# Layer 0's weights rounded on GpSimd beside two attention loops, and more products of ones in five gaps

## The diff under test

Six operations on each 128 x 512 weight went through VectorE; now VectorE does the first (the mask of the exponents) for all three weights within the first loop, and GpSimd does the rest, the first weight in the first loop and the other two in the second. A fused multiply-add of VectorE becomes a multiply once and an add and a subtract, so GpSimd has six operations a weight, 18 in all. The second loop has no generator any more. The counts of `keep_busy` grow: 8 to 20 in the first block, 5 to 9 at the start of a layer norm with transposes, 10 to 17 behind the statistics of an affine stage, none to 16 in a layer norm without transposes, and 12 to 24 behind the transposes of the rounded weights.

```diff
@@ -399,10 +400,10 @@
                 @block.tensor
                 def _(pe):
                     if transposes:
-                        keep_busy(1 if measured_already else 5)
+                        keep_busy(1 if measured_already else 9)
                         for i in range(len(stages)):
                             pe.wait_ge(measured.sem, measured.at(i + 1))
-                            keep_busy(10 if stages[i][2] else 3 if i == len(stages) - 1 else 8)
+                            keep_busy(17 if stages[i][2] else 3 if i == len(stages) - 1 else 8)
                         if constants:
                             pe.wait_ge(consts_loaded.sem, consts_loaded.at(0))
                         for t in range(NT):
@@ -411,6 +412,8 @@
                             if t % 2:
                                 last.then_inc(*transposed.up())
                         keep_busy(3)
+                    else:
+                        keep_busy(16)
 
                 @block.scalar
                 def _(act):
@@ -1443,7 +1446,7 @@
             @block.tensor
             def _(pe):
                 pe.wait_ge(ones_set.sem, ones_set.at(1))
-                keep_busy(8)
+                keep_busy(20)
 
             @block.gpsimd
             def _(pool):
@@ -1504,9 +1507,11 @@
                 cross.pad(pool, keys=True)
                 pool.wait_ge(cross.padded.sem, cross.padded.at(4))
                 reduce_measures(pool)
+                pool.wait_ge(weights_scaled.sem, weights_scaled.at(3))
+                round_weights(pool, (0,))
             narrow_attention(own, causal=True, between=quantise_weights, sync=load_stacks, keys_too=True,
                              pool=pad_and_measure, skip=3)
-            narrow_attention(cross, add=True, between=lambda dve: round_weights(dve, (1, 2)), skip=14, fill=1)
+            narrow_attention(cross, add=True, pool=lambda pool: round_weights(pool, (1, 2)), fill=1)
             with together() as block:
                 @block.vector
                 def _(dve):
@@ -1581,6 +1586,20 @@
                 last = nc.vector.tensor_tensor(by_block(dst)[:, mine, :], by_block(src),
                                                r2[:, mine].unsqueeze(2).broadcast_to([P, each, BLOCK]), MUL)
             go(last)
+
+        def round_blocks_on_gpsimd(pool, dst, t, first):
+
+            blocks = dst.shape[1] // BLOCK
+            dq = block_scales[:, first:first + blocks]
+
+            def go(ins):
+                chain(pool, pool_step, ins)
+            go(nc.gpsimd.tensor_scalar(t, t, 1.0, 4.0, MAX, MIN))
+            go(nc.gpsimd.tensor_scalar(t, t, ROUNDER, None, MUL))
+            go(nc.gpsimd.tensor_tensor(dst, t, dst, ADD))
+            go(nc.gpsimd.tensor_tensor(dst, dst, t, SUB))
+            go(nc.gpsimd.tensor_scalar(dst, dst, FP4_MAX, -FP4_MAX, MIN, MAX))
+            go(nc.gpsimd.tensor_tensor(by_block(dst), by_block(dst), dq.unsqueeze(2).broadcast_to([P, blocks, BLOCK]), MUL))
 
         def round_blocks(dve, dst, t, first=0):
 
@@ -1635,14 +1654,17 @@
             chain(dve, dve_step, nc.vector.tensor_scalar(qscale[:, 0:3], qscale[:, 0:3], FP8_MAX * FP4_MAX, None, MUL))
             yield
             yield from scale_blocks(dve, quantised_weights, [w(n) for n in weight_names], qscale[:, :])
-            yield
-            yield from round_weights(dve, (0,))
-
-        def round_weights(dve, which):
+            bits = mybir.dt.int32
+            for i in range(3):
+                yield
+                mine = slice(512 * i, 512 * (i + 1))
+                nc.vector.tensor_scalar(weights_scratch[:, mine].bitcast(bits), quantised_weights[:, mine].bitcast(bits),
+                                        0x7F800000, None, ALU.bitwise_and).then_inc(*weights_scaled.up())
+
+        def round_weights(pool, which):
             for i in which:
                 mine = slice(512 * i, 512 * (i + 1))
-                yield from round_blocks(dve, quantised_weights[:, mine], weights_scratch[:, mine], 32 * i)
-                yield
+                round_blocks_on_gpsimd(pool, quantised_weights[:, mine], weights_scratch[:, mine], 32 * i)
 
         def reduce_measures(pool):
             pool.wait_ge(measured.sem, measured.at(1))
@@ -1679,7 +1701,7 @@
 
             products([turned(wq[:, i, :], wqT[i], "act") for i in range(3)],
                      vector_first=lambda dve: quantise(dve, xq, [xn[:, :, :].rearrange("p t c -> p (t c)")], w("s_in"),
-                                                       big_k[:, 512:1024]), fill=12)
+                                                       big_k[:, 512:1024]), fill=24)
             products([turned(xq, xqT, "dve")], fill=3)
             hid = big_q[:, 0:2048]
             sg = big_q[:, 2048:4096]
```

More of the change, by code:

```diff
@@ L172, in flamingo @@
         measured = signal("measured")
+        weights_scaled = signal("weights_scaled")
         normed = signal("normed")
```

## What the kernel has to compute

```python
x = x + jnp.tanh(g_xattn[0]) * _L0_xattn_ref(_layernorm(x, axis=-1), ctx_512, ...)
x = x + jnp.tanh(g_ffn[0]) * _L0_ffn_ref(_layernorm(x, axis=-1), ...)
...
def fake_quant_nvfp4(x, global_scale):
    xb = x.reshape(sh[:-1] + (sh[-1] // BLOCK, BLOCK))
    amax = jnp.max(jnp.abs(xb), axis=-1, keepdims=True)
    sc = jnp.clip(amax / FP4_MAX * global_scale, 0.0, FP8_MAX)
    sc8 = sc.astype(jnp.float8_e4m3fn).astype(jnp.float32)
    dq = sc8 / global_scale
    safe_dq = jnp.where(dq == 0.0, 1.0, dq)
    a = jnp.clip(jnp.abs(xb) / safe_dq, 0.0, FP4_MAX)
    q = jnp.sign(xb) * _FP4_VALS[jnp.digitize(a, _FP4_MIDS)]
    return (q * dq).reshape(sh)

def nvfp4_linear(x, w, s_in):
    s_w = fp4_global_scale(w)
    xq = fake_quant_nvfp4(x, s_in)
    wq = fake_quant_nvfp4(w, s_w)
    return jnp.einsum('bsh,oh->bso', xq, wq)
```

## Where the time went without the edit

| | |
|---|---|
| time, median of 3 runs | 939.97 us (936.95 to 949.55) |
| the profiled execution: time, span | 937.66 us, 935.9 us |
| busy: TensorE, VectorE, ScalarE, GpSimd | 844.4 (90%), 551.7 (59%), 429.2 (46%), 206.9 us (22%) |
| mean granted clock of TensorE | 0.985 of full speed |
| first attention loop of layer 0 | about 24 to 74.6 us |
| second attention loop of layer 0 | about 75 to 143 us |
| layer norm ahead of layer 0's feed-forward | 149.0 to 152.0 us |
| products of ones (128 x 512 bf16) | 398, 112.7 us busy |

### Its profile

One profiled execution on the slowest core, in us unless ns is written; L12 is line 12 of the kernel. 1 busy time (PEld: TensorE's weight loads), 2 busy tenths in 40 slices (PEclk: granted clock), 3 DMA queues, 4 the chain that ended last, 5 costly groups with the idle time before them and its releaser, 6 DMA issues. The chain is left out here.

```text
span 935.9 us, 16243 instructions
## 1 busy us (share of the span) xinstructions
PE 844.4 (90%) x6238; PEld 485.2 (52%) x6244; DVE 551.7 (59%) x1290; ACT 429.2 (46%) x671; POOL 206.9 (22%) x269
## 2 busy tenths in 40 slices
PE   7778896979997999979999999999798997899898
PEld 3452343344664466553474566666354764244577
DVE  4687866863876678556225667765483215684413
ACT  4354682523553356547314444442385342377442
POOL 6300000000860299500000266564002200000000
PEclk9899999998999999999999999999999999999999
DMA  5760004041000000022005000000420410600000
GB/s 171 184 112 1 2 1 169 1 167 58 1 2 0 1 2 2 1 60 78 2 1 218 15 1 1 2 1 2 130 42 1 73 33 1 251 1 2 1 1 12
DMA packets 10956, 42.20 MB, mean 45 GB/s; under 512 B 2176, under 2 KB 6720, under 8 KB 9536
## 3 DMA queue, kind: packets, MB, share of 16 engines
q1 hardware_dynamic: 10540, 39.89, 15.0%
q10 hardware_dynamic: 340, 1.28, 0.4%
HBM read 36.97 MB, written 4.19 MB: 44 GB/s over the span
## 5 line engine op out<-in xcount | busy, mean ns | idle before, releaser
L317 PE MATMUL ps<-arena 32*128 32x256 f32 (+5 forms) x1472 | 237.8, 393 | 15.6 <-DVE negmax L777 6.3
L317 PEld LDWEIGHTS ps<-arena 32*128 32x128 f32 (+2 forms) x1472 | 157.0, 159 | 67.2 <-DVE negmax L777 27.8
L777 DVE TENSOR_REDUCE negmax<-ps 128x1 f32<-128x512 f32 (+2 forms) x192 | 119.4, 663 | 34.4 <-PE ps L317 32.6
L317 PE MATMUL ps<-onesb 128*128 128x512 bf16 x398 | 112.7, 394 | 24.4 <-PEq L105 10.1
L1295 DVE TENSOR_REDUCE row_max<-ps 128x1 f32<-128x512 f32 (+1 forms) x160 | 105.4, 686 | 48.7 <-PE ps L317 48.1
L1268 ACT ACTIVATE probs<-ps 128x512 f32<-128x512 f32 x140 | 79.9, 597 | 105.4 <-PE ps L317 105.2
L759 ACT ACTIVATE probs<-ps 128x1024 f32<-128x1024 f32 x96 | 94.2, 984 | 45.0 <-PE ps L317 44.3
L317 PE MATMUL ps<-xnT,weights_odd 128*128 128x512 f32 x160 | 73.7, 593 | 2.2 <-PEq L105 1.4
L317 PEld LDWEIGHTS ps<-onesb 128*128 128x128 bf16 x398 | 36.4, 101 | 71.6 <-issue 28.5
L2031 ACT ACTIVATE probs<-ps,weights_odd 128x512 f32<-128x512 f32 x64 | 44.0, 687 | 58.7 <-PE ps L317 58.6
L2079 DVE SCALAR_TENSOR_TENSOR yT<-ps,prob,yT 128x128 f32<-128x128 f32 x64 | 22.5, 351 | 74.3 <-PE ps L317 74.3
(11 more groups left out here) (281 smaller groups left out, 1205.1 us busy)
## 6 DMA issues: line engine op xcount, KB each, us to landing
weights_odd<-in_w_L1f SPq DMA_DIRECT2D x1, 5120.0 KB, 15.3
weights_odd<-in_w_L2f SPq DMA_DIRECT2D x1, 4954.0 KB, 14.6
weights_odd<-in_w_L3f SPq DMA_DIRECT2D x1, 4180.0 KB, 14.0
weights_even<-in_w_L1x SPq DMA_DIRECT2D x1, 3594.0 KB, 11.8
arena<-q_scratch SPq DMA_DIRECT2D x24, 96.0 KB
arena<-context_q_scratch SPq DMA_DIRECT2D x23, 96.0 KB
context_k_scratch<-yT SPq DMA_DIRECT2D x4, 384.0 KB, 3.5
weights_even<-in_w_L2x SPq DMA_DIRECT2D x1, 1056.0 KB, 8.1
```

The costliest lines, as they stand in the source:

```text
L317: return nc.tensor.matmul(out, lhsT, rhs, start=start, stop=stop, skip_group_check=skip)
L777: nc.vector.tensor_reduce(negmax[:, chunk % 2, t, j:j + per_bank], ps[:, n % 2, :].rearrange("p (a k) -> p a k", k=Lk)[:, :, 0:keys], AX, MAX,
```

## Timing with the edit

The kernel needs nearly the same time, 0.38% less.

The changed kernel took 936.45 us (median of 20 runs, 932.3 to 940.83) beside 940.21 us for the kernel before (20 runs, 935.24 to 949.55). The ratio is 0.9962 with a 95% interval of 0.9945 to 0.998: faster by 0.4%, 3.6 us of 940.2. The profiled execution has a span of 933.7 us, 2.2 us less than the one before; the two executions had different clocks: the mean granted clock, as a share of full speed, was 0.985 before and 0.993 after. Over 29 timed runs of the kernel before it averaged 0.978 and only one run was above 0.985; over the 20 runs of the changed kernel it averaged 0.989. So the trace before is a lucky one, and the two traces differ by less than the times do.

The account below looks back on a forecast made before the run. VectorE and TensorE were taken to bound the two loops. The sum -4.6 - 0.8 + 0.7 + 2.9 - 3.0 - 0.6 + 0.5 + 1.0 + 0.4 = -3.5 us gave 936.5 us, between 931 and 943.

Parts of the forecast that it names:

- The main step: Second attention loop: rounding off VectorE brings two chunks from 18.42 back to 13.79 us, about 4.6 us less.
- the plain norm: Layer norm without transposes: sixteen products of ones outlast it by 0.5 us, a cost.
- GpSimd beside VectorE: Attention loops: GpSimd running beside VectorE may hold up short copies, 0.7 us back.
- the first loop's gain: First attention loop: VectorE loses 2.9 us of rounding, gains two masks; TensorE then sets the step; 0.8 us less.
- estimate of some 20 us for GpSimd's 18 operations: Both loops: by GpSimd's memset rate its operations take some 20 us, fitting beside loops of 30 and 70 us.
- The start: First block: twelve more products push GpSimd's clearing, which ends the next block, and all behind it back by about 2.9 us.
- The clock of layer 0's projections: Start of layer 0's projections: it may gain 0.6 us.
- The two other half-clock stretches: Behind layer 0's norm and at layer 1's start: avoiding half clock is worth 1.9 and 1.7 us; 3.0 counted, unsure.
- The other norms: Norms besides the plain one and layer 2's affine one: added products cost 0.4 us together.
- The affine norm of layer 2: Layer 2's affine norm: 9 and 17 products outlast it by 1 us, a cost.

## Looking back

### Why the prediction was right, and where its steps were wrong

The prediction was 3.5 us less, at 936.5 us; measured was 936.45 us, by the ratio 3.6 us less than the 940.2 before. The main step held. Others missed by up to 1.1 us in both directions, and that the total came out to a tenth is partly luck.

Six kernels were traced: the one before, the changed one, and four with one part of the change alone or taken back (the rounding on GpSimd alone, the added products of ones alone, all but the first block's products, all but those at the plain norm and behind it).

**The main cause is the rounding that left VectorE in the second attention loop.** The prediction read that loop as VectorE's: 13.79 us for two chunks without rounding beside 18.42 with it, so 4.6 us to win. The loop went from 68.37 to 63.70 us, 4.67 us less. It took 63.70 or 63.71 us in all four kernels that had the rounding on GpSimd, whatever their products of ones, and 68.71 with the added products of ones alone. Timed, the rounding alone took 938.03 us beside 941.1 (ratio 0.9966, 0.9937 to 0.9995), the ones alone 943.34 us (1.0039, 1.0015 to 1.0064). The gain is the rounding's, and the ones by themselves cost.

**GpSimd beside VectorE: right in kind, priced too high.** The prediction set 0.7 us aside for short copies of VectorE held up by GpSimd, and 0.8 us as the first loop's gain. VectorE's timeline after shows the first two of them, and GpSimd's the operations that ran beside them:

```profile
68.51 1.01 DVE L789 CAST parts<-negmax 128x8 bf16<-128x8 f32 x1
...
83.51 0.69 DVE L789 CAST parts<-negmax 128x8 bf16<-128x8 f32 x1
...
84.32 5.03 DVE L780 TENSOR_REDUCE negmax<-ps 128x1 f32<-128x512 f32 x8
```

```profile
68.22 1.28 POOL L1599 TENSOR_TENSOR weights_odd<-weights_odd 128x512 f32<-128x512 f32 x1
...
82.91 1.26 POOL L1600 TENSOR_TENSOR weights_odd<-weights_odd 128x512 f32<-128x512 f32 x1
```

A cast of 0.17 us took 1.01, 0.69 and once 0.25 us, 1.4 us more in all over the two loops, and each of the three ended within 0.03 us of the end of GpSimd's operation. The reductions from PSUM, which are most of VectorE's work there, kept their 683 ns (685 before). The Trainium skill, SBUF — State Buffer, section "Who interferes with whom", says that VectorE and GpSimd share a pair of SBUF ports, which copies, casts and tensor-scalar operations can take, and that a tensor_reduce never contends on trn2; these rows agree. One cast does not fit: it began 0.53 us after the start of GpSimd's first operation, which ran from 64.55 to 66.53 us, and took 0.17 us, and so it was in all four kernels; why is open. The held-up casts did not reach the end: from 57 us of the trace before to the end of the first loop the changed kernel won 1.16 us (from 4.14 to 2.98 us behind), where the prediction had 0.1 net of both terms. The prediction's estimate of some 20 us for GpSimd's 18 operations does not come out of the clearing rate that it names: at 3.51 us for 4096 columns they would take some 8 us. They took 23.0, and that the estimate was near is luck; there was room for either.

**The start: the right mechanism, sized too low.** The prediction took 2.9 us for twelve more products in the first block, with the whole of layer 0 behind them. They cost 3.69 us, since the half clock lasted longer than it assumed: 20 products took 7.28 us, which is about 13 at 0.43 and 7 at 0.21 us. Every later landmark up to the first loop carries it, as GpSimd's clearing ends the next block whenever it starts. With 8 products there again the projections began 3.70 us earlier and the second loop ended 4.70 us earlier, 1.0 of it from other places of the half clock in the first loop; that kernel took 934.72 us.

**The clock of layer 0's projections: missed.** The prediction counted 0.6 us from the longer warm start. The granted clock fell there all the same, as it did in all six traces; the changed kernel's stretches:

```profile
16.00:18.00 2.00, 1.75 (x3) 0.73 0.02 3
18.00:20.00 2.00, 2.00 (x4) 0.50 0.03 7
```

The first block's products were long over: TensorE idled in pieces through the norm's block, which lasts until GpSimd's clearing ends, and for 1.94 us ahead of the projections.

**The two other half-clock stretches: won in this trace, and more often with the ones than without.** The prediction counted 3.0 of 3.6 us; the trace gave 1.69 us in the block of the gate and up products and 2.13 us at layer 1's start. From the gate and up products to layer 1's first statistics passed 36.41 us in two of the three kernels that have all the added products there. In the third, with VectorE rounding, the clock fell behind the same products and it was 38.03. In the three without them it was 38.09 or 38.10; with the rounding alone the gate and up products themselves took 7.10 us and the clock fell in the next work. Layer 1's start took 70.87 to 70.90 us in the four kernels with the added products, and 73.00 and 71.32 in the two without. The timed runs say the same of the whole kernel: the mean granted clock averaged 0.986 to 0.989 in the four kernels with added products and 0.976 and 0.978 in the two without.

**The other norms: the step that failed.** The prediction gave 0.4 us to four products more at the start of every other norm, which takes the full clock for granted. At the norm ahead of layer 1's feed-forward the clock fell to half among the products; twelve took 4.35 us, the transposes behind them began 4.14 us after the norm in place of 2.27, and the feed-forward's first products 5.82 us after it in place of 4.31. These 1.51 us were lost in all four kernels with twelve products there, the one with VectorE's rounding among them. With the rounding alone the clock fell there too and eight products took 2.81 us, and 0.68 us were lost: so the fall by itself cost 0.68 in that trace, and four more products at the half clock another 0.83. The trace before is the only one of six in which the clock did not fall there.

The other 0.56 of the 2.07 us are not the products'. They are lost further on in the same feed-forward in all four kernels with GpSimd's rounding, the one without added products among them, and not with the products of ones alone; the cause is open. The affine norm of layer 2 went as predicted: 26 products in 5.77 us outlast VectorE, 1.06 us against 1.0, and the plain norm 0.60 against 0.5.

Set beside the landmarks that the traces before and after share, the start came out 0.8 us over the prediction and the other norms with what lies behind them 1.1 us over (2.07 - 0.33 + 0.30 - 0.54 = 1.50 in place of 0.4). The two stretches of the clock came out 0.8 us better. The first loop with the projections ahead of it came out as summed, by two misses that cancel, and the small rest was 0.2 over. So the traces differ by 2.2 us and not by 3.5. The timed difference of 3.6 us is larger, at least in part because the trace before had a mean clock 0.007 above the average of its kernel's runs and the trace after only 0.004 (0.985 beside 0.978, 0.993 beside 0.989); either kernel's runs spread over 8 us and more.

What the ones are worth beside the rounding the times alone leave open: both together have the ratio 0.9962, the rounding alone 0.9966, and the intervals of 0.3% cover anything from a cost of some 3 us to a gain of the same size. The ones alone cost 0.4%; if that simply added, both together would stand near 1.000, which the interval of the two together excludes but those of the parts do not. The recorded clocks narrow it, as an estimate. Within the runs of each kernel the time falls by 0.5 to 0.8 us for each 0.001 of mean clock (straight lines through the runs of each of the six). The ones raise the mean clock by 0.008 alone and by 0.012 beside the rounding, so that they win back some 4 to 6 and 6 to 10 us. Since the time does not fall with them, they cost about as much or more elsewhere: the start's 3.7 us, the norms, and what no run here isolates.

### What to carry to other kernels

Work moved off the engine that sets a loop's step is worth what the step shows with and without it: 4.63 us by the chunks that had none, 4.67 measured, though the twelve operations add up to 6.6 us of VectorE's time in that loop. An engine that is well over twice as slow can take it (7.6 us for a weight on GpSimd, 2.9 for the same part on VectorE) if the rest of the loop is long enough; look at which of the first engine's operations the other can hold up. Products that keep TensorE's clock up must end before the wait that they fill also at half the clock: price them at 0.43 us each and not at 0.21, above all where a barrier or a transpose stands behind them. One profile shows where the clock fell in one execution; before paying for a stretch, see whether it is the same in a second, and compare the mean granted clock over all timed runs.

### What the runs showed that was not expected

The half clock comes in stretches of about 3 to 7 us. Some places are common: layer 0's projections and a part of the first attention loop between 32 and 45 us had it in all six traces, the norm ahead of layer 1's feed-forward in five. Others differ from one execution to the next, also in work that no edit touched and with TensorE busy. With the rounding alone one began between 374 and 376 us, and TensorE had been busy for 9.87 of the 10 us up to 374, at the full clock and much of it with matmuls over 32 of the 128 partitions. The six executions spent from 14 to 48 us at 1.2 GHz. The length of the slow start moves as well: 20 products in the first block took 7.17, 7.28 and 7.44 us in three kernels, and eight took 3.21 or 3.59. The Trainium skill, TensorE: Matmul & The Clock Gate, section "Part 1: The HAM clock gate", calls the number of slow matmuls at the start run-variable; these rows agree.

GpSimd's rounding of one 128 x 512 weight takes 7.6 us, not evenly. Its timeline beside the second loop:

```profile
77.98 1.92 POOL L1597 TENSOR_SCALAR weights_odd<-weights_odd 128x512 f32<-128x512 f32 x1 [5.28 <-SPq L105]
79.99 1.50 POOL L1598 TENSOR_SCALAR weights_odd<-weights_odd 128x512 f32<-128x512 f32 x1
81.57 1.26 POOL L1599 TENSOR_TENSOR weights_odd<-weights_odd 128x512 f32<-128x512 f32 x1
82.91 1.26 POOL L1600 TENSOR_TENSOR weights_odd<-weights_odd 128x512 f32<-128x512 f32 x1
84.26 0.62 POOL L1601 TENSOR_SCALAR weights_odd<-weights_odd 128x512 f32<-128x512 f32 x1
84.97 1.05 POOL L1602 TENSOR_TENSOR weights_odd<-weights_odd 128x512 f32<-128x512 f32 x1
```

Three tensor-scalar operations on tiles of one shape took 1.92, 1.50 and 0.62 us: max and min with 1.0 and 4.0, one multiply, min and max with 6.0 and -6.0. The tensor-tensor operations lie between them, so the count of inputs doesn't order them. VectorE took 0.42 us for the first and the third of these shapes.
